# Router inside the last attention layer, shared experts for both token halves first, down product with token rows

## The diff under test

- The second self attention runs `routed_pipeline`. Within its pipeline each pair gets, three to four steps after its attention, the router's normalised row (DVE, instead of a copy of the mean), two transposes (PE), two copies (ACT), the low half (POOL), and its logits. The logits come with tokens as PSUM rows, so they are not transposed back.
- The experts are a further layer of the same program block; the last steps of the attention and the router, and the first experts, are written out engine by engine.
- The order of experts is now: the two shared ones for the first token half (numbers 0, 1), the two shared ones for the second half (2, 3), the 32 routed ones for the first half (4 to 35), the same for the second half (36 to 67). Routing weights are first needed by number 4.
- The down product has token rows: the activations are the stationary operand, the 256 output columns move. It is 12 products of 256 columns where it was 6 of 512. OT and the transposes back are gone; DVE adds PSUM to X directly, in four groups of eight additions instead of two.

The core of the diff:

```diff
+def routed_pipeline(eng, body):
+    body(-1, 1, True, False, False, False, 0)
+    yield
+    body(0, 0, True, True, False, False, 0)
+    body(1, 1, True, True, True, False, 0)
+    body(2, 0, True, True, True, True, 0)
+    body(3, 1, True, True, True, True, 0)
+    with eng.Fori(0, (NPAIR - 6) // 2) as j:
+        body(2 * j + 4, 0, True, True, True, True, 0)
+        body(2 * j + 5, 1, True, True, True, True, 0)
+    body(NPAIR - 2, 0, True, True, True, True, 0)
+    body(NPAIR - 1, 1, False, True, True, True, 0)
+    yield
...
+                g["route"]["logits"](eng, i - 4, u)
...
+                g["route"]["turn"](eng, i - 3, v)
...
-        yield from long_pipeline(eng, body)
+        if not proj:
+            g["tail5"]["tensor"] = dict(turn=turn, pv=pv)
+        yield from pipeline(eng, body)
...
-        def next_keep(t, u):
-            eng.wait_ge(x_mv, t + 1)
-            eng.tensor_copy(g["mean6"][:, bass.ds(t, 1)], nmv[:, u, 0:1]).then_inc(x_mean, 1)
 
...
+                g["route"]["row"](eng, i - 2, u, nmv[:, u, 0:1])
+            if not proj and isinstance(i, int) and i >= NPAIR - 2:
+                g["first_low"](eng, i - NPAIR + 2)
...
+                g["route"]["logits_out"](eng, i - 4)
...
+                g["route"]["turned"](eng, i - 3, v)
...
+                g["first_high"](eng, i - NPAIR + 2)
...
+                g["route"]["low"](eng, i - 3, v)
+            if not proj and isinstance(i, int) and i == 2:
+                g["route"]["presets"](eng)
+                g["wb_ones"](eng)
...
+    def row(eng, t, u, mean):
+        if off(t):
+            return
+        eng.wait_ge(x_rs, given(x_rs) + t + 1)
+        eng.wait_ge(r_T, given(r_T) + t - 1)
+        eng.nop(nofuse=True)
+        eng.tensor_scalar(hn[:, u, :], X[:, t, :], mean, rs[:, bass.ds(t, 1)],
+                          ALU.subtract, ALU.mult).then_inc(r_h, 1)
+    def turn(eng, t, u):
+        if off(t):
+            return
+        eng.wait_ge(r_h, t + 1)
+        eng.wait_ge(r_lt, given(r_lt) + t)
+        for c in range(HALF):
+            ins = eng.transpose(ps[:, RB, c * P:(c + 1) * P], hn[:, u, c * P:(c + 1) * P], ident[:, :])
+        ins.then_inc(r_T, 1)
+    def turned(eng, t, u):
+        if off(t):
+            return
+        eng.wait_ge(r_T, given(r_T) + t + 1)
+        eng.wait_ge(r_l, given(r_l) + t - 1)
+        eng.wait_ge(r_hl, given(r_hl) + t - 1)
+        block = ps[:, RB, 0:DIM].rearrange("p (c t) -> p c t", c=HALF)
+        eng.activation(Hh[:, :, t, :], block, ACT.Copy)
+        eng.activation(hT[:, u, :, :], block, ACT.Copy).then_inc(r_ht, 1)
+    def low(eng, t, u):
+        if off(t):
+            return
+        eng.wait_ge(r_ht, t + 1)
+        eng.tensor_tensor(Hl[:, :, t, :], hT[:, u, :, :], Hh[:, :, t, :].bitcast(F32), ALU.subtract).then_inc(r_hl, 1)
+    def logits(eng, t, u):
+        if off(t):
+            return
+        eng.wait_ge(r_ht, t + 1)
+        for c in range(HALF):
+            ins = eng.matmul(ps[:, RB, DIM:DIM + EXPERTS], hT[:, u, c, :], wr[:, c, :], start=(c == 0), stop=(c == 1))
+        ins.then_inc(r_l, 1)
+    def logits_out(eng, t):
+        if off(t):
+            return
+        eng.wait_ge(r_l, given(r_l) + t + 1)
+        eng.activation(logit[:, t, :], ps[:, RB, DIM:DIM + EXPERTS], ACT.Copy).then_inc(r_lt, 1)
...
-                def down(E, u, tt, first, last):
-                    eng.wait_ge(m_al, given(m_al) + 2 * E + tt + 1)
-                    if tt == 0:
-                        eng.wait_ge(m_ld_, given(m_ld_) + E + 1)
-                    for m in range(2):
-                        w = slice(512 + m * P, 512 + (m + 1) * P)
-                        bank = ps[:, OB[m][tt], :]
-                        eng.matmul(bank, wh[:, u, w], ah[:, tt, :], start=first, stop=False)
-                        eng.matmul(bank, wh[:, u, w], al[:, tt, :], start=False, stop=False)
-                        ins = eng.matmul(bank, wl[:, u, w], ah[:, tt, :], start=False, stop=last)
-                    ins.then_inc(m_d, 1)
...
-                def turn_back(s):
-                    eng.wait_ge(m_ot, 4 * s + 4)
-                    for q in range(8):
-                        for m in range(2):
-                            ins = eng.transpose(ps[:, 4 + q // 2, (q % 2) * DIM + m * P:(q % 2) * DIM + (m + 1) * P],
-                                                OT[:, 2 * m + q // 4, (q % 4) * P:(q % 4 + 1) * P], ident[:, :])
-                        if q % 2:
-                            ins.then_inc(m_tt, 1)
...
+        def down(n, u, tt):
+            first = isinstance(n, int) and n in FIRST
+            last = isinstance(n, int) and n in LAST
+            eng.wait_ge(m_al, given(m_al) + 2 * n + tt + 1)
+            if tt == 0:
+                eng.wait_ge(m_ld_, given(m_ld_) + weight(n) + 1)
+            if first and n:
+                eng.wait_ge(m_y, 8 * FIRST.index(n) + 4 * tt - 4)
+            for j in range(4):
+                w = slice(j * P, (j + 1) * P)
+                block = ps[:, OB[tt] + j // 2, DIM * (j % 2):DIM * (j % 2 + 1)]
+                eng.matmul(block, ah[:, tt, w], wh[:, u, DN], start=first and j % 2 == 0, stop=False)
+                eng.matmul(block, ah[:, tt, w], wl[:, u, DN], start=False, stop=False)
+                ins = eng.matmul(block, al[:, tt, w], wh[:, u, DN], start=False,
+                                 stop=last and j % 2 == 1)
+            ins.then_inc(m_d, 1)
...
+        turn, pv = tail5["tensor"]["turn"], tail5["tensor"]["pv"]
+        logits, rturn = route["logits"], route["turn"]
+        yield
+        logits(eng, 12, 0)
+        vacated_front()
+        gate_up(0, 0, 0, 0)
+        turn(15, 1, 1)
+        rturn(eng, 13, 1)
+        pv(15, 1, 1)
+        gate_up(0, 0, 1, 0)
+        logits(eng, 13, 1)
+        gate_up(1, 1, 0, 0)
+        rturn(eng, 14, 0)
+        gate_up(1, 1, 1, 0)
+        logits(eng, 14, 0)
+        vacated_back(0)
+        down(0, 0, 0)
+        rturn(eng, 15, 1)
+        half_up(2, 0, 0, 1, 0)
+        logits(eng, 15, 1)
+        half_up(2, 0, 0, 1, 1)
+        vacated_back(1)
+        down(0, 0, 1)
+        down(1, 1, 0)
+        gate_up(2, 0, 1, 1)
+        down(1, 1, 1)
+        gate_up(3, 1, 0, 1)
+        eng.wait_ge(m_sg, given(m_sg) + 2 * 3)
+        route["weights_turn"](eng, 0, GB[1])
+        down(2, 0, 0)
+        eng.wait_ge(route["r_wt"], 1)
+        gate_up(3, 1, 1, 1)
+        down(2, 0, 1)
+        for n in range(4, 9):
+            step(n, n % 2, 0)
+        gate_up(9, 1, 0, 0)
+        eng.wait_ge(m_sg, given(m_sg) + 2 * 9)
+        route["weights_turn"](eng, 1, GB[1])
+        down(8, 0, 0)
+        eng.wait_ge(route["r_wt"], 2)
+        gate_up(9, 1, 1, 0)
+        down(8, 0, 1)
+        with eng.Fori(0, (NE - 8) // 2) as j:
+            step(2 * j + 10, 0, 0)
+            step(2 * j + 11, 1, 0)
+        for n in range(NE + 2, NE + 4):
+            step(n, n % 2, 1)
+        with eng.Fori(0, (NE - 4) // 2) as j:
+            step(2 * j + NE + 4, 0, 1)
+            step(2 * j + NE + 5, 1, 1)
+        down(N - 1, 1, 0)
+        down(N - 1, 1, 1)
...
+        def add(n, tt):
+            group, s = GROUP.get(n, (3, 1))
+            eng.wait_ge(m_d, given(m_d) + 2 * n - 2 + tt + 1)
+            if group > 1:
+                eng.wait_ge(m_y, 8 * group - 8)
+            for j in range(4):
+                i = 8 * s + 4 * tt + j
+                eng.tensor_tensor(X[:, i, :], ps[:, OB[tt] + j // 2, DIM * (j % 2):DIM * (j % 2 + 1)], X[:, i, :],
+                                  ALU.add).then_inc(m_y, 1)
...
+        t = tail5["vector"]
+        yield
+        t["add_x"](14, 0)
+        t["next_stats"](14, 0)
+        t["next_mean"](14, 0)
+        route["routing"](eng, 0, [0])
+        t["row"](14, 0)
+        t["normalise"](15, 1)
+        t["add_x"](15, 1)
+        t["next_stats"](15, 1)
+        t["next_mean"](15, 1)
+        mul(0, 0)
+        low_d(0, 0)
+        t["row"](15, 1)
+        low_a(0, 0)
+        mul(0, 1)
+        low_d(1, 1)
+        route["routing"](eng, 0, [1])
+        low_a(0, 1)
+        mul(1, 0)
+        route["routing"](eng, 0, [2])
+        mul(1, 1)
+        low_a(1, 0)
+        mul(2, 0)
+        low_a(1, 1)
+        route["routing"](eng, 0, [3])
+        low_a(2, 0)
+        add(2, 0)
+        mul(2, 1)
+        low_a(2, 1)
+        add(2, 1)
+        mul(3, 0)
+        low_gu(eng, 2, 0)
+        low_a(3, 0)
+        mul(3, 1)
+        low_a(3, 1)
+        from_sixth(eng, body)
+        add(N, 0)
+        add(N, 1)
...
```

More of the change, by code:

```diff
@@ L261, in build @@
             causal5, = local((self_heads, 5))
+            _, moe = local((router,), (experts,))
         with nc.Block() as block:
@@ L1098, in body, with row @@
                 mask(i, 1)
-            if late and not proj:
-                next_keep(i - 2, u)
             if front:
                 v_out(i + 1, v)
-        yield from long_pipeline(eng, body)
+            if not proj:
```

(293 more changed lines are left out.)

251 lines of the change are left out of this document (30 added, 221 removed).

## The program it belongs to

```python
logits = einsum('th,eh->te', x, gate_w); scores = sigmoid(logits)       # 32 experts
masked = where(two best of four groups, scores + gate_bias, 0.0)
topk_w = 2.5 * scores[top 8 of masked] / (their sum + 1e-20)
g = einsum('th,eih->eti', x, expert_gate); u = einsum('th,eih->eti', x, expert_up)
outs = einsum('eti,ehi->eth', silu(g) * u, expert_down)                  # EDIM = 128
final = sum over the 8 chosen experts of outs * topk_w
out = residual + final + mlp(x, shared_gate, shared_up, shared_down)     # inner width 256
```

## The kernel as it stood

| | before |
|---|---|
| time, median of 3 runs | 1316.04 us (1314.11 to 1318.54) |
| the profiled execution: its time, its span | 1316.23 us, 1314.1 us |
| PE busy | 1207.7 us, 92% |
| PEld busy | 949.2 us, 72% |
| DVE busy | 800.6 us, 61% |
| ACT busy | 645.4 us, 49% |
| POOL busy | 559.3 us, 43% |
| mean granted clock of PE | 0.977 |

### Its profile

How to read it: one execution, slowest core, us unless ns; L and a number is a source line. 1 busy time by engine, 2 the same in 40 slices (tenths; PEclk the granted TensorE clock), 3 DMA queues, 4 the chain that set the end, 5 groups by cost and what they waited for, 6 DMA issues and landing times. The chain is left out here.

```text
span 1314.1 us, 30226 instructions
## 1 busy us (share of the span) xinstructions
PE 1207.7 (92%) x9768; PEld 949.2 (72%) x9776; DVE 800.6 (61%) x1775; ACT 645.4 (49%) x1374; POOL 559.3 (43%) x824
## 2 busy tenths in 40 slices
PE   6899999989996778988886899999999999999998
PEld 5677777767774446866664688888888788888886
DVE  4688888857766883658885854444444444444443
ACT  5766666634445885544444333444443443333443
POOL 2244444467774443547775233333332233333331
PEclk9999999989999997999997899999999999999999
DMA  8200000000001000200000133333333433333331
GB/s 280 57 17 16 16 16 8 2 1 1 0 0 33 0 1 26 72 1 2 0 0 25 61 124 112 108 110 107 111 110 111 133 112 112 112 111 107 110 109 57
DMA packets 34042, 81.89 MB, mean 62 GB/s; under 512 B 4356, under 2 KB 11524, under 8 KB 33992
## 3 DMA queue, kind: packets, MB, share of 16 engines
q1 hardware_dynamic: 32808, 79.95, 18.7%
q10 hardware_dynamic: 1184, 1.31, 0.3%
HBM read 78.87 MB, written 2.38 MB: 62 GB/s over the span
## 5 line engine op out<-in xcount | busy, mean ns | idle before, releaser
L2275 POOL TENSOR_TENSOR sw<-sg,wb 128x512 f32<-128x512 f32 x136 | 176.4, 1297 | 399.1 <-ACT sg L2174 384.1
L2229 DVE TENSOR_TENSOR a<-sw,ps 128x512 f32<-128x512 f32 x136 | 93.6, 688 | 234.7 <-POOL sw L2275 234.6
L2179 ACT ACTIVATE ah<-a 128x512 fp32r<-128x512 f32 x136 | 86.0, 632 | 288.2 <-DVE a L2229 279.3
L2102 PE MATMUL ps<-Hh,wh 128*128 128x512 f32 x544 | 216.2, 397 | 2.3 <-DVE wl L2215 2.3
L2104 PE MATMUL ps<-Hh,wl 128*128 128x512 f32 x544 | 214.3, 394 | 0.0
L2103 PE MATMUL ps<-Hl,wh 128*128 128x512 f32 x544 | 213.3, 392 | 0.0
L658 ACT ACTIVATE Pr<-ps,mx 128x256 f32<-128x256 f32 x256 | 104.1, 480 | 61.0 <-DVE mx L559 61.0
L2233 DVE TENSOR_TENSOR al<-a,ah 128x512 fp32r<-128x512 f32 x136 | 94.2, 693 | 62.6 <-ACT ah L2179 59.2
L2102 PEld LDWEIGHTS ps<-Hh,wh 128*128 128x128 f32 x544 | 102.8, 189 | 25.3 <-issue 3.4
L2104 PEld LDWEIGHTS ps<-Hh,wl 128*128 128x128 f32 x544 | 102.8, 189 | 24.2
L2103 PEld LDWEIGHTS ps<-Hl,wh 128*128 128x128 f32 x544 | 102.9, 189 | 23.0
(11 more groups left out here) (232 smaller groups left out, 2431.1 us busy)
## 6 DMA issues: line engine op xcount, KB each, us to landing
wb<-token_weights SPq DMA_DIRECT2D x66, 512.0 KB, 3.6
raw<-in_ew SPq DMA_DIRECT2D x68, 384.0 KB, 3.0
cT<-in_ctxT SPq DMA_DIRECT2D x16, 256.0 KB, 2.7
cx<-in_ctxT SPq DMA_DIRECT2D x15, 256.0 KB, 2.8
X<-in_x SPq DMA_DIRECT2D x1, 1536.0 KB, 7.1
wqkv<-in_wqkv SPq DMA_DIRECT2D x2, 768.0 KB, 5.4
raw3g<-in_wg SPq DMA_DIRECT2D x1, 1024.0 KB, 5.4
raw3u<-in_wu SPq DMA_DIRECT2D x1, 1024.0 KB, 7.4
```

Source lines behind the costliest of these rows:

```text
L2102: eng.matmul(ps[:, bank, :], wh[:, u, w], HhT[:, c, cols], start=(c == 0), stop=False)
L2229: eng.tensor_tensor(a[:, tt, :], sw[:, tt, :], ps[:, UB[tt], :], ALU.mult).then_inc(m_a, 1)
L2275: eng.tensor_tensor(sw[:, tt, :], sg[:, tt, :], wb[:, u, tt * UT:(tt + 1) * UT], ALU.mult).then_inc(m_sw, 1)
```

## Expected

TensorE was taken to bound the kernel where the change acts. From 1316 us, 28 for the overlap and 4 at the end come off and 13 for the down product are added: 1297 us, range 1278 to 1320.

## Timing with the edit

Change in run time: -1.7%.

| | before | after |
|---|---|---|
| time, median | 1315.07 us (4 runs, 1312.96 to 1318.54) | 1292.87 us (4 runs, 1291.23 to 1295.99) |
| ratio to before | | 0.9831, 95% interval 0.9802 to 0.9861 |
| profiled execution: span | 1314.1 us | 1290.9 us |
| mean granted clock of PE | 0.977 | 0.985 |

What follows compares the result with a forecast made beforehand.

Steps and rivals of the forecast that it cites:

- Overlap: Between the attention thinning out at 700 us and experts at full rate from 742.6 us: 42 us winnable, 28 expected back.
- Lengthening of the attention: In the attention, the router's per-pair work adds about 0.5 us in each of 16 pairs, 8 us off the gain.
- Six microseconds for DVE's sharing with the routing: While the first four experts share DVE with the routing and sixteen more additions, 6 us of the gain go.
- End: After the last product, copies to OT and transposes cost about 4.5 us; direct additions keep the rest: 4 us gained.
- Down product: In the experts, 1,632 products of 256 columns at 0.123 us need 201 us instead of 188: 13 us lost.
- The way to the other side: Rival at the down product: weight loads really occupy 189 ns, down takes 308 us, kernel about 1404 us; slower 0.17.

## Afterwards

### Why the prediction was right

The forecast was 1297 us as 1316 - 28 - 4 + 13; the kernel took 1292.87 us against 1315.07 (ratio 0.9831, 0.9802 to 0.9861). The main cause of the 22 us is that the first experts now run while the last attention pairs, the router and the routing are worked out: with the router still inside the attention but the experts held back until the first routing weights existed, the kernel took 1310.38 us, 17.5 us more. The new form of the down product alone is no cause of it: put alone into the kernel before, where it also shortens the end, it gave a ratio of 1.0013 (0.9994 to 1.0031).

The profiled spans can be added up. Behind the last product stood 8.7 us and now stand 4.3. Taking from that product's end 136 tiles of 4.1467 us (before) and 4.2268 us (after) gives the moment at which the experts would have begun without any loss: 1305.4 - 563.9 = 741.5 us and 1286.6 - 574.8 = 711.8 us. The attention's first values arrive on DVE at 573.68 and 570.96 us; the change does not touch what stands ahead of them, so those 2.7 us belong to the two executions (with the down product alone changed, they arrive at 570.77 us). The rest is 167.8 us and 140.8 us.

```profile
573.68 1.25 DVE L1029 TENSOR_TENSOR Vs<-ps,bv 64x128 f32<-64x128 f32 x4 [2.49 <-PE ps L958]
...
570.96 1.25 DVE L1052 TENSOR_TENSOR Vs<-ps,bv 64x128 f32<-64x128 f32 x4 [2.49 <-PE ps L975]
```

| term, us | forecast | in the traces |
|---|---|---|
| overlap, with the turn between the halves | -28 | -27.0 |
| end, additions straight from PSUM | -4 | -4.4 |
| rate of the products, 136 x (4.2268 - 4.1467) | +13 | +10.9 (down 4.1, gate and up 6.8) |
| difference ahead of the change, between the two executions | | -2.7 |
| sum | -19 | -23.2 (spans 1314.1 and 1290.9) |

- **Overlap, 28 of 42 us.** The size was right. PE's first expert product moved from 726.64 to 704.49 us, 22.1 us, of which 19.4 are more than the 2.7 us between the executions; and what is lost behind it fell from 14.9 to 7.3 us (the distance to 741.5 and 711.8). With the first experts held back behind the routing, the same subtraction gives 1302.1 - 136 x 4.2262 - 570.1 = 157.2 us, so the cover is worth 157.2 - 140.8 = 16.4 us. The turn between the halves (transposes, a wait for the additions, transposes of weights) was 4.2 us. What is left, 27.0 - 16.4 - 4.2 = 6 us, is the router's move into the attention and the expert weights that now come early, net of what they cost there; no run takes these apart. A wait of 2.3 us for the first split expert weights (wl) stands in the kernel before, and neither in the kernel after nor in the one without the cover.
- **Lengthening of the attention, forecast at 8 us.** From its first values on DVE to its last masked scores it took 696.03 - 573.68 = 122.4 us before and 699.76 - 570.96 = 128.8 us after: 6.4 us for 16 pairs, 0.4 us each. With the down product alone changed, whose attention is that of the kernel before, it took 123.1 us, so 5.7 us by that trace. Reading the slack off DVE's 7.82 and POOL's 7.42 busy of 10 us was good enough.
- **Six microseconds for DVE's sharing with the routing.** The prediction took 6 us off the overlap because the first four experts share DVE with the routing and more additions. This step was wrong, though its size came out by luck. PE waited 1.0 us in all from 703 us to the end, and never for DVE; DVE was 8.3 to 8.7 of 10 us busy in 720 to 740 us and kept up: the routing's weights are needed only by the fifth expert. The 7.3 us between the first product (704.5 us) and the loss-free start (711.8 us) were lost on PE itself. Nine products took 3.94 us, 0.43 us apart at the lower clock (0.58 mean over 700 to 710 us), instead of 9 x 0.234 = 2.1 us: 1.8 us. The attention's and router's last transposes, logits and attention products, which stand between the experts' products, took 3.6 us by the distances between starts. The remaining 1.9 us stand at the changes from one kind of product to the other, waits included.
- **The clock.** PE was busy 6.88 of 10 us in 690 to 700 us; its granted clock fell to half of 2.4 GHz at 698 us and stayed there until 708 us. With the experts held back it stayed there until 728 us, and was 0.50 and 0.59 in 710 to 720 and 720 to 730 us. The Trainium skill ("TensorE: Matmul & The Clock Gate", section "What's actually happening") says that the throttled state is the default and activity releases it; the trace agrees with 0.43 and then 0.23 us per product. The cover is worth more than the idle time it fills: PE's waits from 703 us on add up to 13.8 us with the experts held back and to 1.0 with the cover, 12.8 us less, while the loss-free start moved by 16.4. That the other 3.6 us are the longer time at the lower clock fits, but no run shows it apart.
- **End, forecast at 4 us.** The step (copies and transposes go, additions stay) held, with 4.4 us. The rows that it read give 1307.77 + 2.81 - 1305.6 = 5.0 us up to the last transpose, where it said about 4.5.
- **Down product, forecast at 13 us.** The agreement of +13 with +10.9 is luck. The 13 us were for the down products alone, at 0.123 us for 256 columns. Measured were 0.118 us; the price was 4% too high, and as a small difference of two large numbers (201 - 188 us) the term came out three times too large: a tile's down products take 1.42 us where they took 1.39, 136 x 0.030 = 4.1 us. The other 136 x 0.050 = 6.8 us are the gate and up products (2.81 us a tile where it was 2.76), which the diff does not change and which the prediction put at nothing. With the weights stationary and 512 columns moving in the kernel after, a tile took 4.18 us instead of 4.2268: so the form costs 136 x 0.047 = 6.4 us in all, part of it in the gate and up products, and 4.5 us remain that the form of down does not explain.
- **The way to the other side, 1404 us.** This rival needed the weight load to occupy PE for its listed 189 ns. Loads are still listed with 188 to 189 ns, yet a load and a product of 256 columns were started every 118 ns, so the listed time is not time for which a load holds PE up. The Trainium skill (same page, section "LDWEIGHTS (loading the stationary operand)") gives columns / 1.2 ns, for 128 columns an estimate of 107 ns; the trace's 118 ns do not contradict it.

Left open: why the unchanged gate and up products cost 0.230 us in the kernel before, 0.234 in the kernel after, 0.232 with the long down product there, and 0.234 in one half but 0.230 in the other with the down product alone put into the kernel before. PE did not wait and its clock read 1.00 in all of them. It is neither the form of down alone nor the merged program alone; where the instructions or operands lie was not tried. Each of these rates is read from one execution; the kernel without the cover shows 0.234 us as the kernel after does.

### What to carry to other kernels

Where one engine will be full for the rest of a kernel, subtract its full-rate work from its last instruction: the distance to the moment at which the stage before thins out is all that an overlap can win, and here 27 of 42 us came back. Order the work so that what needs no late value (here the shared experts, whose weight is 1) stands between a slow chain and its first reader; that cover gave 16 us, while moving the chain's beginning ahead gave at most the 6 us that are left by subtraction. An operand order that drops a transpose may double the weight loads: price it by the distance between starts of short products, not by the listed load. Where a term is the small difference of two large ones, an error of 4% in a price is most of the term; and a sum that comes out does not show that its terms did.

### What the runs showed that was not expected

- The same 512-column products with nothing waiting and the clock at 1.00 took 0.230 to 0.234 us depending on the program, and within one program 0.234 and 0.230 us in two loops of the same instructions. Over 136 tiles that is up to 136 x 12 x 0.004 = 6.5 us, 0.5% of the kernel; a change of rate by 1 to 2% in a loop that was not touched can therefore not be put down to a cause without a run that isolates it.
- A weight load of 128 x 128 32-bit numbers and a product of 256 columns fit in 0.118 us, just over half of the 0.230 to 0.234 us of 512 columns: halving the moving operand cost 2 x 0.118 - 0.232 = 0.004 us per pair.
